# Order of the first stage and one sum on GpSimd in an eight-core attention and feed-forward layer

**Profiler page.** How to read it: one execution, slowest core, us unless ns; L and a number is a source line. 1 busy time by engine, 2 the same in 40 slices (tenths; PEclk the granted TensorE clock), 3 DMA queues, 4 the chain that set the end, 5 groups by cost and what they waited for, 6 DMA issues and landing times.

```text
span 1519.4 us, 31652 instructions; the slowest of 8 cores (1512.8 to 1519.4 us)
## 1 busy us (share of the span) xinstructions
PE 1408.8 (93%) x9256; PEld 809.9 (53%) x9256; DVE 1173.5 (77%) x3196; ACT 790.1 (52%) x1642; POOL 182.5 (12%) x374
## 2 busy tenths in 40 slices
PE   2779999999999999999999999867999999999996
PEld 1455566666666666566666666544444444444442
DVE  4978788888888878878888888765577777777777
ACT  3860677767767777777777777677000100101001
POOL 1000111211211111102112112212100000000000
PEclk9999999999999999999999999978999999999998
DMA  9644333623614624434335237955843243342222
GB/s 250 226 98 75 68 60 66 114 50 71 119 36 85 109 46 85 82 66 91 65 68 107 53 67 124 147 93 150 262 109 111 96 140 98 111 138 84 97 56 83
DMA packets 181734, 154.14 MB, mean 101 GB/s; under 512 B 164384, under 2 KB 164384, under 8 KB 173376
## 3 DMA queue, kind: packets, MB, share of 16 engines
q0 software_dynamic: 15840, 89.73, 24.9%
q1 hardware_dynamic: 165728, 62.40, 19.1%
HBM read 132.19 MB, written 29.36 MB: 106 GB/s over the span
## 4 chain that ended last, share of the span: by engine, by line
PE 54%; DVE 26%; issue 8%; DMA 6%; ACT 3%; SPq 1%; DVEq 1%; POOL 0%; ACTq 0%; POOLq 0%
PE P L405 22%; PE P L497 13%; PE P L511 12%; PE P L456 4%; PE P L439 4%; DVE QN L625 3%; DMA KFM<-QN 3%; DVE T L542 3%; DVE QR L552 3%; DVE QST L559 2%; DVE T L545 2%; DMA AFM<-xb 2%; DVE OUTH L656 2%; DVE XST L576 2%; DVE XB L667 1%
## 5 line engine op out<-in xcount | busy, mean ns | idle before, releaser
L405 PE MATMUL P<-WH,LNXT 128*128 128x384 bf16 x4096 | 758.3, 327 | 14.2 <-ACT VPAD L759 10.5
L405 PEld LDWEIGHTS P<-WH,LNXT 128*128 128x128 bf16 x4096 | 394.9, 98 | 276.1 <-issue 30.2
L797 ACT ACTIVATE XB<-P 128x512 bf16<-128x512 f32 (+3 forms) x640 | 330.5, 521 | 13.9 <-PE P L439 11.2
L802 ACT ACTIVATE S4B<-XB 128x512 bf16<-128x512 bf16 (+3 forms) x379 | 219.5, 579 | 54.6 <-ACT XB L797 1.7
L439 PE MATMUL P<-QFM,KFM 128*128 128x512 bf16 (+3 forms) x640 | 225.9, 358 | 7.5 <-DVE KFM L637 4.5
L511 PE MATMUL P<-SW,L2F 128*128 128x512 fp8e4 x1024 | 223.3, 379 | 0.8 <-DMA L2F<-LN2C 0.8
L497 PE MATMUL P<-LNXT,WH 128*128 128x512 bf16 x1024 | 223.3, 379 | 0.1
L511 PEld LDWEIGHTS P<-SW,L2F 128*128 128x128 bf16 x1024 | 100.0, 98 | 122.0 <-issue 1.2
L497 PEld LDWEIGHTS P<-LNXT,WH 128*128 128x128 bf16 x1024 | 100.2, 98 | 120.7 <-issue 0.2
L848 POOL TENSOR_TENSOR S4B<-S4B,TRI 128x128 bf16<-128x128 bf16 x160 | 76.3, 478 | 703.4 <-ACT S4B L802 700.7
L542 DVE TENSOR_TENSOR T<-P,CS 128x256 f32<-128x256 f32 x256 | 106.5, 416 | 60.4 <-PE P L405 59.8
(11 more groups left out here) (100 smaller groups left out, 1089.4 us busy)
## 6 DMA issues: line engine op xcount, KB each, us to landing
WH<-wqkv POOLq DMA_DIRECT2D x16, 1536.0 KB, 13.5
X<-xb POOLq DMA_DIRECT2D x9, 1024.0 KB, 5.1
out<-X POOLq DMA_DIRECT2D x9, 1024.0 KB, 4.6
XB<-fwt POOLq DMA_DIRECT2D x16, 512.0 KB, 8.0
LNXT<-wout POOLq DMA_DIRECT2D x16, 512.0 KB, 13.0
attn_sc<-AFM SPq DMA_DIRECT2D x15, 512.0 KB, 16.2
XB<-xb SPq DMA_DIRECT2D x7, 1024.0 KB, 6.9
WH<-attn_sc POOLq DMA_DIRECT2D x13, 512.0 KB, 5.9
```

What stands on the lines that cost most here:

```text
L405: mm = t.matmul(PQ[m % 2][:, 0:384], LNXT[:, m * E + kc * 128:m * E + (kc + 1) * 128], WH[par][:, kc * 384:(kc + 1) * 384], start=(kc == 0 ...
L797: s.activation(S2B[u % 4][:, 0:nj], PS[u % 4][:, 0:nj], ACTF.Square).then_inc(s2, 1)
L802: s.activation(S4B[u % 8][:, 0:nj], S2B[u % 4][:, 0:nj], ACTF.Square).then_inc(s4, 1)
```

**Starting point.**

| | before |
|---|---|
| median of 3 runs | 1522.74 us |
| lowest of them | 1521.87 us |
| the profiled execution's own time | 1520.92 us |
| its span, slowest core | 1519.4 us |
| PE busy | 1408.8 us (93%) |
| DVE busy | 1173.5 us (77%) |
| ACT busy | 790.1 us (52%) |
| POOL busy | 182.5 us (12%) |
| PE busy from 60 to 90 us | 22.66 us |
| PE busy from 100 to 150 us | 44.53 us |
| DVE busy from 100 to 150 us | 41.02 us |
| PE busy from 240 to 600 us | 353.21 us |

**Computes.**

```python
def layernorm(x): return (x - mean(x)) / sqrt(var(x) + 1e-5)

def attn(x):                                   # x: 2048 x 2048, 16 heads of 128
    q, k, v = split(x @ w_qkv)                 # w_qkv: 2048 x 6144
    q, k = rope(q), rope(k)                    # x1*c - x2*s, x1*s + x2*c
    q, k = layernorm(q) * ln_scale + ln_bias, layernorm(k) * ln_scale + ln_bias   # per head
    a = tril((q @ k.T) ** 4)
    return concat_heads((a / sum(a)) @ v) @ w_out

def ffn(x):
    bw = sign(w) * mean(abs(w), axis=1)        # one factor per output column
    return x @ bw.T + bias

x = x + layernorm(attn(layernorm(x)))
x = x + layernorm(ffn(layernorm(x)))
```

**Change tried.** Three things are changed. In the first stage VectorE makes the factors of blocks 1 to 3 before the statistics of the next block instead of behind them, and the loop of each engine does the work on head 0's projection one step earlier (k-2 for TensorE, now written behind the transposes; k-3 for VectorE and ScalarE). For head 1 alone the sum of the two rotary products is issued by GpSimd (semaphore qrg), and VectorE takes the statistics of a row block one block later.

```diff
--- before.py
+++ after.py
@@ -308,6 +308,7 @@
         consts, ones = sem("consts"), sem("ones")
         xst, xag, xsd, xrc, xnm = sem("xst"), sem("xag"), sem("xsd"), sem("xrc"), sem("xnm")
         lnc, xtr, xev = sem("lnc"), sem("xtr"), sem("xev")
+        qrg = sem("qrg")
         pq, t1s, t2s, vp, qr = sem("pq"), sem("t1s"), sem("t2s"), sem("vp"), sem("qr")
         qst, hst, hsd, qn, qf = sem("qst"), sem("hst"), sem("hsd"), sem("qn"), sem("qf")
         tq = sem("tq")
@@ -412,10 +413,7 @@
 
 
             w.wait_ge(d_id, 16)
-            for k in range(MC + 3):
-                if k >= 3:
-                    for b in range(4):
-                        project(0, k - 3, b)
+            for k in range(MC + 2):
                 m = k - 1
                 if 0 <= m < MC:
                     w.wait_ge(lnc, m + 1)
@@ -427,6 +425,9 @@
                                               (m % 2) * E + (kc + 1) * 128],
                                           IDENT[:], start=True, stop=True)
                         mm.then_inc(xtr, 1)
+                if k >= 2:
+                    for b in range(4):
+                        project(0, k - 2, b)
             for kind, h, a, b in steps():
                 if kind == "qkv":
                     project(h, a, b)
@@ -539,6 +540,7 @@
             def rope(h, m):
                 n, b = h * 16 + m, m % 2
                 w.wait_ge(pq, n + 1)
+                w.wait_ge(qrg, min(n - 17, MC))
                 v.tensor_tensor(T1[b][:], PQ[b][:, 0:256],
                                 AP(CS, m * 128, [[2 * MC * 128, 128], [0, 2], [1, 128]]),
                                 AOT.mult).then_inc(t1s, 1)
@@ -547,11 +549,21 @@
                                 AP(CS, (MC + m) * 128,
                                    [[2 * MC * 128, 128], [0, 2], [1, 128]]),
                                 AOT.mult).then_inc(t2s, 1)
+                if h == 1:
+                    if m > 0:
+                        row_stats(h, m - 1)
+                    return
                 w.wait_ge(t1s, n + 1)
                 w.wait_ge(t2s, n + 1)
                 v.tensor_tensor(QR[:, m * 256:(m + 1) * 256], T1[b][:], T2[b][:],
                                 AOT.add).then_inc(qr, 1)
-                w.wait_ge(qr, n + 1)
+                row_stats(h, m)
+
+            def row_stats(h, m):
+                if h == 1:
+                    w.wait_ge(qrg, m + 1)
+                else:
+                    w.wait_ge(qr, (h * 16 if h == 0 else h * 16 - 16) + m + 1)
                 w.wait_ge(hst, 7 * h)
                 for k in range(2):
                     col = 2 * m + k
@@ -568,14 +580,16 @@
                                 AOT.mult).then_inc(xnm, 1)
 
 
-            for k in range(MC + 4):
+            for k in range(MC + 3):
+                if 2 <= k <= 4:
+                    factors(k - 1)
                 if k < MC:
                     w.wait_ge(d_x[k % 5], 16 * (k // 5 + 1))
                     w.wait_ge(xag, k)
                     for nb in range(4):
                         v.bn_stats(XST[:, nb * 6:nb * 6 + 6],
                                    XIN[k % 5][:, nb * 512:(nb + 1) * 512]).then_inc(xst, 1)
-                if 2 <= k <= MC:
+                if 4 < k <= MC:
                     factors(k - 1)
                 if k < MC:
                     w.wait_ge(xst, 4 * (k + 1))
@@ -583,11 +597,11 @@
                     v.bn_aggr(XM[k % 2][:, 0:2], XST[:]).then_inc(xag, 1)
                 if k == 0:
                     factors(0)
-                if k == 4:
+                if k == 3:
                     w.wait_ge(d_ct, 16)
                     w.wait_ge(d_st, 16)
-                if k >= 4:
-                    rope(0, k - 4)
+                if k >= 3:
+                    rope(0, k - 3)
             w.wait_ge(ones, 4)
             w.wait_ge(xtr, 32)
             v.memset(AP(LNC, 128, [[2 * E, 128], [129, 16], [1, 1]]), 1.0).then_inc(ones, 1)
@@ -599,8 +613,8 @@
                 if kind == "qkv" and bb == 3:
                     rope(h, a)
                 elif kind == "stats":
-
-
+                    if h == 1:
+                        row_stats(h, MC - 1)
                     w.wait_ge(qst, 32 * (h + 1))
                     me, ve, mo, vo = (AP(QST, k, [[192, 128], [6, 32]]) for k in (1, 2, 4, 5))
                     v.tensor_tensor(SMA[:], me, mo, AOT.add).then_inc(hst, 1)
@@ -779,8 +793,8 @@
                     w.wait_ge(xag, k + 1)
                     s.activation(xm[:, 2:3], xm[:, 1:2], ACTF.Sqrt,
                                  bias=cp(C_EPS)).then_inc(xsd, 1)
-                if k >= 4:
-                    values(0, k - 4)
+                if k >= 3:
+                    values(0, k - 3)
             for kind, h, a, bb in steps():
                 if kind == "qkv" and bb == 3:
                     values(h, a)
@@ -838,8 +852,21 @@
                         allow_slow_non_contiguous=True).then_inc(d_bet, 16)
             w.wait_ge(lnc, 11)
             wload(1)
+
+            def rotated(m):
+                n, b = MC + m, m % 2
+                w.wait_ge(t1s, n + 1)
+                w.wait_ge(t2s, n + 1)
+                w.wait_ge(qn, 2 * (m + 1))
+                g.tensor_tensor(QR[:, m * 256:(m + 1) * 256], T1[b][:], T2[b][:],
+                                AOT.add).then_inc(qrg, 1)
+
             for kind, h, a, b in steps():
-                if kind == "wload":
+                if kind == "qkv" and h == 1 and b == 1 and a > 0:
+                    rotated(a - 1)
+                elif kind == "stats" and h == 1:
+                    rotated(MC - 1)
+                elif kind == "wload":
                     wload(h)
                 elif kind == "s" and b - 4 * a >= 0:
                     u = unit(h, a, b)
```

**Forecast.** No engine is full in the first 160 us, where a two-block loop sets the pace; behind it TensorE is full. Start-up +4.3 us and head 1 -2.8 us sum to +1.5 us, giving 1524 us, range 1517 to 1529.

**Effect.** The kernel now needs 1.0% more time.

The kernel after the change takes 1537.78 us in the median, the kernel before 1522.66 us in the runs beside it. The ratio is 1.0105, 95% interval 1.009 to 1.012: slower by about 1%, some 16 us, and outside the predicted range. Times are medians over all runs, and a few runs of nearly every kernel are several per cent slower, with a lower granted clock on one die; the ratios leave these out.

A forecast was written before the change was run, and what follows sets the result against it.

The forecast's parts named there:

- a loop would close: First 160 us, x normalisation: VectorE rotating block k-3 ahead of block k+1's statistics closes a two-block loop, 5.48 us per block.
- TensorE's own order would not change: First stage: transposes of block 1, projection 0, transposes 2, projection 1, the same before and after.
- the forecast of 10.97: First stage: two blocks of the loop take 10.97 us, 5.48 each, against 4.88 per block before.
- the forecast of 4.3: Start-up while x blocks are normalised: about +4.3 us, from a loop losing 5 us over about ten blocks.
- the term of that loop for transposes and projection: First stage: 4.02 us from the normalising write's end at 95.85 to the previous block's rotation at 99.87.
- The early factors: First stage: block 1's write sat idle 7.27 us, but blocks 2 to 4 wait for x; under 1 us survives to block 5.
- The tail behind block 15: End of the first stage: unchanged, since TensorE's order is unchanged.
- a second term: Head 1: VectorE sheds the sum, releasing head 0's transposes earlier; 4 x 0.64 and 0.3 us of lag give -2.8 us.
- The saving of 0.64 us a block: Head 1, four weight-sign blocks: VectorE sheds 0.64 us each, from the second product's end to the statistics.
- The strongest way to a shorter time: Loop stays open as projections end earlier; start keeps 4.88 us per block, early factors keep 3 us; 1517 us with head 1.
- TensorE, full behind the stage, passes the difference on: Behind start-up and head 1: TensorE is full, so the net difference of +1.5 us reaches the total time.

**Why the prediction was wrong.**

The prediction was 1524 us in a range of 1517 to 1529; the kernel takes 1537.78 us, 1.05% slower than before. The main cause is the step of head 0's rotation from k-4 to k-3 on VectorE, which closes a loop over two blocks with an idle stretch of 3.7 us for TensorE in each turn, behind which TensorE runs at half its clock. With this shift on VectorE alone the kernel is slower by 1.43%; with everything else of the change kept and the shift taken back it is faster by 0.26%.

- That a loop would close over rotation, statistics, factors, normalising write, transposes and projection, and that TensorE's own order would not change, was right. With TensorE's idle stretches filled, so that its clock stayed at 1.00, two blocks took 10.83 us against the forecast of 10.97, and the stage ended 4.8 us later than before on core 7 (5.4 us in the mean of the eight cores) against the forecast of 4.3.
- The step that failed is the term of that loop for transposes and projection, set at 4.02 us. It was read where TensorE idled 1.22 us before each block's transposes. In the new loop it idles 3.7 us in every second block, comes back at a granted clock of one half (1.2 instead of 2.4 GHz), and the term is 6.83 us. Two blocks then take 13.66 us and the stage ends 18.3 us later on core 7, not 4.3: 13.5 us of it is the clock, shown by filling TensorE's gaps with 240 useless products in all, which took these 13.5 us off the stage and brought the kernel from 1.05% to 0.34% slower. The prediction worked out the loop's period, but did not ask how long TensorE would wait inside it. The Trainium skill (TensorE: Matmul & The Clock Gate, section What's actually happening) says that "the default state is throttled, and activity releases the throttle"; the traces here agree, with a projection at 2.76 us in the kernel before, at 4.82 us after an idle stretch, and at 2.76 us again in the next block.
- The early factors were thought to save under 1 us at block 5. That held for them alone: they bring the end of the stage 0.2 us forward in the mean of the eight cores (107.91 against 108.14 us), and nothing shows in the total (ratio 0.9991, 0.9971 to 1.0011). With the shift it did not hold: the stage ended 5.4 us earlier with them than without, in the mean. This lead is won before the loop takes over (block 4 is written at 42.65 instead of 47.35 us, in the mean); why it is so much larger than without the shift was not tested. It makes the shift look less bad than it is: the shift of rotation and copy alone costs 1.49%.
- The tail behind block 15 was called unchanged. It grew from 10.59 us (from the write at 98.64 to the rotated head at 109.23) to 11.51 us (115.99 to 127.50) on core 7. TensorE was still in a projection at the low clock (4.70 us from 114.72) when this block was written, and began its transposes at 119.25, 1.16 us behind the write instead of 0.25.
- In head 1 a second term failed, set at -2.8 us. VectorE does release the transposes of head 0 earlier, but by 1.3 us, both with GpSimd's sums alone (37.14 instead of 38.43 us behind the rotated head 0, on core 7) and in the full change. And this is not passed on: the scaling of k, for which head 0's attention waits, starts 46.1 us behind the rotated head 0 in the kernel before, 46.2 us with the sums alone and 46.1 us after the full change, in the mean of the eight cores, because VectorE then waits longer for the transposed k (2.30 to 3.35 us with the sums alone, 0.22 to 1.56 us before). So the term is worth nothing. Why the transposes land no earlier was not tested. The saving of 0.64 us a block counted what leaves VectorE, not what GpSimd does to it from outside: the sign of 512 columns went from 409 to 780 ns while GpSimd summed. The Trainium skill (SBUF — State Buffer, section Who interferes with whom) describes a port pair that VectorE's copies, casts and tensor-scalar instructions in their two-port modes and GpSimd take in turn, the later one waiting until the earlier is done. The rows fit that: in the full change a sum on GpSimd ran from 159.36 to 160.08 us, and the sign that started at 159.47 ended at 160.37, 0.29 us behind it. No run here took the port as its only variable.
- The strongest way to a shorter time, that the loop would not close, fell: it closed in every kernel that had VectorE's shift and in none without.
- That TensorE, full behind the stage, passes the difference on held: in the mean of the eight cores it is 18.9 us at the end of the stage and at the scaling of k, and 19.0 us at the output projection.

**What to carry to other kernels.**

When a change ties two engines more closely, work out the period of the new loop, and then TensorE's longest idle stretch inside it: if that is longer than those behind which the traces show the full clock every time, price the work behind it at the low clock too. Here the loop itself cost 4.8 us and the clock 13.5. A step of lag between engines is not waste merely because nobody waits in it; it is what keeps such a loop open, and it should be shortened only when the work that it brings forward is on the path. When work moves to GpSimd, look at which VectorE instructions will run beside it, and not only at the one that left. And follow a saving to the next engine that waits for it: here 1.3 us were won at the issue of a transfer and none at its end.

**What the runs showed of the hardware.**

TensorE kept its full clock through a regular idle of 1.22 us in every 4.88 us and lost it at 3.69 us in every 13.66 us. Single waits between the two went either way, so their length alone does not tell: behind 2.58 us with GpSimd's sums alone (core 3) TensorE ran at half its clock, behind 3.04 us with the early factors alone (core 7) it did the transposes at full clock (1.05 us) and lost it in the projection (4.44 us), behind 3.18 us after the full change (core 0, granted clock 1.00 from 150 to 200 us) at full clock. In the slow loop its busy time over 45 us was the same as before (33.92 against 33.99 us) while it took three tenths fewer products (207 against 297 in the trace), so only the granted clock and the duration of one product show the loss. Useless products in the idle stretch made the kernel faster by about 0.7%. A sum of 128x256 f32 on GpSimd took 0.73 us in the mean, against 0.43 us on VectorE. In the stretch with these sums the sign, the masking and the norm on VectorE took 0.08 to 0.37 us longer in the mean, while the sum of absolute weights on VectorE (693 against 692 ns) and the rotary products (419 against 418 ns) did not.
